# Attention scores in four 32-row groups of the PE array, with keys masked by head parity

### What does this kernel compute?

```python
# 8 tiles, 128 queries, 112 main keys + 16 extra (dca) keys, H = 16 heads of HD = 16
q = _ln((x @ Wq + bq).reshape(b, s1, H, HD), qn_w, qn_b)
k = _ln(kv[..., :HD], kn_w, kn_b)                # main keys
k_dca = _ln(kv_dca[:, :, 0], kn_dca_w, kn_dca_b)  # extra keys
ctx = _attn(qT, k, v)            # softmax(q k^T / sqrt(HD)) v, over the main keys
ctx_dca = _attn(qT, k_dca, v_dca)  # a softmax of its own over the extra keys
x = x + tanh(g_xattn) * ((ctx + ctx_dca) @ Wo + bo)
x = x + tanh(g_ffn) * ffn(_layernorm(x))         # expert retrieval, not touched
```

### Which lines change?

ScalarE writes the transposed keys twice, into `k2`: once with the rows of the even heads kept, once with those of the odd heads (scale and bias are multiplied by a parity of 0 or 1, made once at the start by VectorE). A score matmul then contracts over 32 rows, which hold two heads, against 256 columns (even copy, odd copy); the four row groups write to four banks. GpSimd's `diagonals` and the tile `k_diag` are gone. The scores of both head groups are now one block with one semaphore, so the second one moves ahead of `context`; on VectorE both `softmax_shift` move ahead of `take_context`, and on ScalarE the second `exps` moves ahead, into the step before. The heads lie in another order in the scores, and `context` puts them back.

```diff
+        k2 = area[:, 0:2 * G * P].rearrange("p (g a c) -> p g a c", g=G, a=2)
+        place = [(r, g, a) for r in range(RG) for g in range(G) for a in range(2)]
+        head_at = [g * HG + 2 * r + a for r, g, a in place]
...
-            def diagonals(t):
-
-                pool.wait_ge(s("k_t_ready"), 2 * (t + 1))
-                for g in range(G):
-                    reuse(pool, "scores_ready", G * t + (g + 1 - G))
-                    pool.tensor_tensor(k_diag[:, g, :, :], k_t[:, g, :].unsqueeze(1).broadcast_to([P, HG, P]),
-                                       head_mask[:, :].unsqueeze(2).broadcast_to([P, HG, P]), ALU.mult).then_inc(s("k_diag_ready"), 1)
...
-                reuse(act, "k_diag_ready", G * t)
-                act.activation(k_t[:, :, 0:MAIN], tk[:, :, 0:MAIN], ACT.Identity, scale=wb[:, 2:3], bias=wb[:, 3:4]).then_inc(s("k_t_ready"), 1)
-                act.activation(k_t[:, :, MAIN:P], tk[:, :, MAIN:P], ACT.Identity, scale=wb[:, 4:5], bias=wb[:, 5:6]).then_inc(s("k_t_ready"), 1)
-                reuse(act, "scores_ready", G * t)
+                if at(t, 0):
+                    act.wait_ge(s("wb_k_ready"), 1)
+                reuse(act, "scores_ready", t)
+                for a in range(2):
+                    act.activation(k2[:, :, a, 0:MAIN], tk[:, :, 0:MAIN], ACT.Identity, scale=wb_k[:, a, 0:1], bias=wb_k[:, a, 1:2]).then_inc(s("k2_ready"), 1)
+                    act.activation(k2[:, :, a, MAIN:P], tk[:, :, MAIN:P], ACT.Identity, scale=wb_k[:, a, 2:3], bias=wb_k[:, a, 3:4]).then_inc(s("k2_ready"), 1)
...
             def attention(t):
                 if there(t - 1):
                     take_ctx(t - 1)
-                if there(t):
-                    exps(t, 1)
                 if there(t + 1):
                     take_qk(t + 1)
...
                 if there(t + 1):
                     exps(t + 1, 0)
+                    exps(t + 1, 1)
...
                 if there(t + 1):
                     softmax_shift(t + 1, 0)
+                    softmax_shift(t + 1, 1)
                 if there(t):
                     take_context(t)
-                if there(t + 1):
-                    softmax_shift(t + 1, 1)
...
-            def scores(t, g):
+            def scores(t):
                 pe.wait_ge(s("q_t_ready"), t + 1)
+                pe.wait_ge(s("k2_ready"), 4 * (t + 1))
                 if at(t, 0):
                     pe.wait_ge(s("simw_ready"), 4)
-                pe.wait_ge(s("k_diag_ready"), G * t + g + 1)
-                reuse(pe, "prob_t_ready", G * t + (g + 1 - G))
-                for half in range(2):
-                    last = mm(bank[4 + 2 * g + half], q_t[:, g, :],
-                              k_diag[:, g, half * HG // 2:(half + 1) * HG // 2, :].rearrange("p h c -> p (h c)"), start=True, stop=True)
+                reuse(pe, "prob_t_ready", G * t)
+                for g in range(G):
+                    for r in range(RG):
+                        rows = slice(32 * r, 32 * (r + 1))
+                        last = mm(bank[4 + r][:, g * 2 * P:(g + 1) * 2 * P], q_t[rows, g, :], k2[rows, g, :, :].rearrange("p a c -> p (a c)"),
+                                  start=True, stop=True)
                 last.then_inc(s("scores_ready"), 1)
...
                 if there(t + 1):
-                    scores(t + 1, 0)
+                    scores(t + 1)
...
-                if there(t + 1):
-                    scores(t + 1, 1)
```

More of the change, by code:

```diff
@@ L83, in gated_xattn_peer_kernel @@
         wb = sb("wb", [P, 6])
+        parity = sb("parity", [P, 2])
+        wb_k = sb("wb_k", [P, 2, 4])
         bo_t = sb("bo_t", [P, D])
@@ L108, in mask_area @@
             return area[:, i * PAIRS * P // 2:(i + 1) * PAIRS * P // 2].bitcast(bf16).rearrange("p (a b) -> p a b", a=a)
-        k_diag = heads_area(0, H).rearrange("p (g h) c -> p g h c", g=G)
+        RG = P // 32
+        k2 = area[:, 0:2 * G * P].rearrange("p (g a c) -> p g a c", g=G, a=2)
+        place = [(r, g, a) for r in range(RG) for g in range(G) for a in range(2)]
+        head_at = [g * HG + 2 * r + a for r, g, a in place]
         shifted = heads_area(1, H)
@@ L126, in gated_xattn_peer_kernel @@
         q_t = area2[:, 3584:3840].rearrange("p (g c) -> p g c", g=G)
-        k_t = area2[:, 3840:4096].rearrange("p (g c) -> p g c", g=G)
         wret_sb = area4[:, 0:1024].rearrange("p (c n) -> p c n", n=P)
@@ L352, in _ @@
                                     base=0, pattern=[[-HD, HG]], channel_multiplier=1))
-            link(pool.affine_select(out=head_mask[:, :], in_=head_mask[:, :], compare_op=ALU.is_ge, fill=0.0,
-                                    base=HD - 1, pattern=[[HD, HG]], channel_multiplier=-1))
+            pool.affine_select(out=head_mask[:, :], in_=head_mask[:, :], compare_op=ALU.is_ge, fill=0.0,
+                               base=HD - 1, pattern=[[HD, HG]], channel_multiplier=-1).then_inc(s("head_mask_ready"), 1)
             link(pool.memset(side_mask[:, :], 1.0))
@@ L396, in attention @@
             def attention(t):
-                if there(t + 1):
-                    diagonals(t + 1)
                 if there(t - 1):
@@ L650, in _ @@
             dve.wait_ge(s("side_mask_ready"), 1)
+            dve.wait_ge(s("head_mask_ready"), 1)
+            link(dve.tensor_reduce(parity[:, :], head_mask[:, :].rearrange("p (r a) -> p a r", a=2), X, ALU.add))
+            dve.wait_ge(s("wb_in"), 16)
+            dve.tensor_tensor(wb_k[:, :, :], wb[:, 2:6].unsqueeze(1).broadcast_to([P, 2, 4]), parity[:, :].unsqueeze(2).broadcast_to([P, 2, 4]),
+                              ALU.mult).then_inc(s("wb_k_ready"), 1)
             link(dve.tensor_copy(v_ext[:, :, :, :, SUM].rearrange("p b h s -> p (b h) s"), side_mask[:, :].unsqueeze(1).broadcast_to([P, B * H, 2])))
@@ L690, in softmax_shift @@
                 sc = wide[:, g * HG * P:(g + 1) * HG * P].rearrange("p (h k) -> p h k", k=KEYS)
-                dve.wait_ge(s("scores_ready"), G * t + g + 1)
+                dve.wait_ge(s("scores_ready"), t + 1)
                 for side, c0, c1 in sides:
@@ L703, in take_context @@
                 pv = [bank[1 + g][:, 0:HG * 2 * (HD + 1)].rearrange("p (h s d) -> p h s d", h=HG, s=2) for g in range(G)]
+                dve.wait_ge(s("pv_ps"), G * (t + 1))
                 for g in range(G):
-                    dve.wait_ge(s("pv_ps"), G * t + g + 1)
                     last = dve.reciprocal(rsum[:, g * HG:(g + 1) * HG, :], pv[g][:, :, :, SUM])
@@ L974, in context @@
                 pe.wait_ge(s("v_ready"), 2 * min(t + 3, B) if isinstance(t, int) else 2 * (t + 3))
[L975 to L979, removed]
+                for u in range(G):
+                    pe.wait_ge(s("prob_t_ready"), G * t + u + 1)
+                    for n in range(u * HG, (u + 1) * HG):
+                        g, h = divmod(head_at[n], HG)
+                        last = mm(bank[1 + g][:, h * 2 * (HD + 1):(h + 1) * 2 * (HD + 1)], prob_t[:, n, :],
+                                  v_ext[:, bass.ds(t, 1), head_at[n], :, :].rearrange("p b s d -> p (b s d)"), start=True, stop=True)
                     last.then_inc(s("pv_ps"), 1)
```

### What does the profiler show before the change?

How to read it: one execution, slowest core, us unless ns; L and a number is a source line. 1 busy time by engine, 2 the same in 40 slices (tenths; PEclk the granted TensorE clock), 3 DMA queues, 4 the chain that set the end, 5 groups by cost and what they waited for, 6 DMA issues and landing times.

```text
span 440.2 us, 12418 instructions
## 1 busy us (share of the span) xinstructions
PE 374.6 (85%) x4765; PEld 314.2 (71%) x4780; DVE 351.5 (80%) x1179; ACT 212.8 (48%) x452; POOL 51.4 (12%) x57
## 2 busy tenths in 40 slices
PE   0839898989988997846799999899999999993996
PEld 0625666757766685826789799798898898882985
DVE  3798789779778335688987988989989989988770
ACT  1203452463463471462674764764764746744510
POOL 2453321430430400000000000000000000000000
PEclk9976989998998898886899999999999999998889
DMA  7205306000000000040500500500403205005000
GB/s 230 73 23 163 113 1 209 19 13 5 18 0 1 0 1 1 2 191 4 194 3 2 205 4 1 204 0 21 183 0 115 89 0 199 5 0 205 5 13 13
DMA packets 14659, 27.88 MB, mean 63 GB/s; under 512 B 4770, under 2 KB 12964, under 8 KB 13476
## 3 DMA queue, kind: packets, MB, share of 16 engines
q1 hardware_dynamic: 14628, 27.46, 17.9%
HBM read 26.28 MB, written 1.18 MB: 62 GB/s over the span
## 4 chain that ended last, share of the span: by engine, by line
DVE 39%; PE 35%; issue 14%; ACT 6%; DMA 3%; POOL 1%; DVEq 1%; SPq 1%; ACTq 0%; POOLq 0%
PE wide L1152 9%; PE wide L1133 6%; DVE wt_hi L877 6%; PE wide L961 4%; PE bank L978 3%; DVE qk_bits L674 3%; DVE pick L786 2%; DVE area L842 2%; DVE z_k L853 2%; DVE area L852 2%; DVE side_i L812 2%; PE bank L1133 2%; PE bank L1080 2%; PE bank L1161 2%; PE bank L926 2%
## 5 line engine op out<-in xcount | busy, mean ns | idle before, releaser
L1161 PE MATMUL bank<-up_sb,area 128*128 128x256 f32 x256 | 57.2, 382 | 0.7 <-ACT area L562 0.7
L1161 PEld LDWEIGHTS bank<-up_sb,area 128*128 128x128 f32 x256 | 48.0, 190 | 7.0 <-ACT area L562 0.8
L1152 PEld LDWEIGHTS wide<-wt_hi,area 128*128 128x128 bf16 x1536 | 40.5, 97 | 13.0 <-DVE wt_hi L877 8.0
L1152 PE MATMUL wide<-wt_hi,area 128*128 128x32 bf16 x1536 | 41.4, 178 | 8.4 <-DVE wt_hi L877 8.4
L523 ACT ACTIVATE area<-wide 128x512 bf16<-128x512 f32 x72 | 41.1, 600 | 9.0 <-PE wide L1101 6.9
L842 DVE TENSOR_TENSOR area<-lo_hi_k,iota_row 128x2048 bf16<-128x2048 bf16 x32 | 38.8, 1220 | 1.3 <-issue 1.3
L386 POOL TENSOR_TENSOR area<-area,head_mask 128x1024 f32<-128x1024 f32 x16 | 30.0, 1895 | 78.4 <-ACT area L434 78.4
L961 PE MATMUL wide<-area 128*128 128x512 f32 x64 | 37.9, 727 | 0.8 <-POOL area L386 0.5
L442 ACT ACTIVATE area<-area 128x1024 f32<-128x1024 f32 x16 | 16.9, 1057 | 43.2 <-DVE area L697 43.2
L1133 PE MATMUL wide<-area 128*128 128x32 bf16 x1152 | 31.7, 177 | 5.7 <-DVE area L827 5.5
L1133 PEld LDWEIGHTS wide<-area 128*128 128x128 bf16 x1152 | 30.3, 96 | 6.1 <-DVE area L827 5.8
(11 more groups left out here) (159 smaller groups left out, 736.7 us busy)
## 6 DMA issues: line engine op xcount, KB each, us to landing
area<-lo_scratch SPq DMA_DIRECT2D x8, 2048.0 KB, 7.3
up_sb<-up SPq DMA_DIRECT2D x1, 2048.0 KB, 9.2
x<-x SPq DMA_DIRECT2D x1, 1024.0 KB, 7.0
area<-x_t SPq DMA_DIRECT2D x8, 128.0 KB, 2.0
wup_sb<-w_up_t SPq DMA_DIRECT2D x1, 1024.0 KB, 5.1
down_sb<-down_t SPq DMA_DIRECT2D x1, 1024.0 KB, 5.0
out<-y_out SPq DMA_DIRECT2D x8, 128.0 KB, 6.8
area<-w_kv SPq DMA_DIRECT2D x1, 512.0 KB, 3.9
```

Of the source, the lines that this page charges most:

```text
L1152: last = mm(bank[scatter_bank[q]][:, j * 2 * EC:(j + 1) * 2 * EC], pick_k[:, pair, :], wt_hi[:, part, pair, :], start=part == 0, stop=part ...
L1161: last = mm(bank[2][:, 0:D], wt_e[:, c, :], up_sb[:, c, :], start=c == 0, stop=c == EC - 1)
```

### What were the times without the change?

| stretch of the profiled run, us | PE busy | DVE busy | ACT busy | POOL busy | granted PE clock |
|---|---|---|---|---|---|
| 30 to 60 | 26.66 | 24.31 | 10.42 | 7.49 | 0.76 |
| 74 to 90 (one step) | 14.15 | 13.18 | 7.72 | 4.64 | 1.00 |
| 90 to 106.3 (one step) | 16.02 | 13.31 | 7.72 | 4.59 | 0.90 |
| 106.3 to 122.5 (one step) | 14.29 | 13.49 | 7.72 | 4.59 | 1.00 |
| 122.5 to 138.7 (one step) | 14.31 | 13.30 | 7.72 | 4.59 | 1.00 |
| 138.7 to 155 | 14.74 | 8.59 | 7.06 | 4.52 | 0.79 |
| 175 to 440 (experts) | 232.81 | 224.45 | 144.56 | 0.81 | 0.95 |

### What was expected?

The prediction took VectorE's loop in the attention as the bound: 2.6 + 0.7 - 1.4 = 1.9 us per step, about 11 us over six, less gains in first and last steps, net about +9 us: 449 us, range 442 to 460 us.

### Faster or slower?

Change in run time: +5.6%.

The changed kernel takes 463.62 us (median of four runs, 462.94 to 464.47) against 438.68 us for the kernel before on the same chip: a ratio of 1.0555, 95% interval 1.0481 to 1.063. It is slower, as forecast, but by 25 us and not by 9, and 3.6 us above the upper end of the range.

The account below looks back on a forecast made before the run.

Parts of the forecast that it names:

- not by 9: Whole kernel: the forecast net loss, about +9 us, giving 449 us; slower by over 1% had chance 0.76.
- the upper end of the range: Whole kernel time: the forecast range was 442 to 460 us, so its upper end is 460 us.
- VectorE closes the loop: Attention, one step per tile of about 16.25 us: VectorE closes it; both softmax groups ahead of take_context add some 2.6 us.
- The second copy of the keys costs 0.7 us: Attention step: ScalarE writes the keys twice ahead of the squares, claimed to cost 0.69 us more.
- The end of GpSimd's masked keys gives back 1.4 us: Attention step: without GpSimd's 3.75 us of masked keys, VectorE's qk_bits falls from 1.60 to about 0.2 us.
- six steps: about 11 us: Attention: a loss of 1.9 us per step, over six steps, claimed to make about 11 us.
- The three terms: Attention step: 2.6 us softmax on the loop, plus 0.7 us second key copy, minus 1.4 us from qk_bits.
- would add to it: Attention: more idle time on TensorE may lower its granted clock and add to the loss; no size given.
- TensorE's shorter work to change almost nothing: Attention step: score matmuls may shrink from 3.8 us to one or two; TensorE ends ahead of VectorE, so almost no gain.
- The last steps: End of the attention, where keys and scores wait for GpSimd: claimed to gain about 1 us.
- the first ones: First attention steps, with no context yet: claimed to gain the 1.4 us or so without the loss.

### Why was the prediction right in direction and wrong in size?

**The main cause.** The changed kernel is slower (463.6 against 438.7 us) because two costs of about the same size joined the loop that sets the step: VectorE's second softmax group, 2.55 us per step, and the matmuls on that loop that TensorE now runs at half clock, 2.46 us. The granted clock fell from 1.00 to 0.67 in these steps; the forecast had the first cost and left out the second. With VectorE's order as before and GpSimd's keys gone, it is the shape of the score block that lowers the clock. One block of 32-row matmuls ahead of the context took 462.4 us (clock 0.66 to 0.70), the same split in two around the context 449.2 us (0.80), and split with 128-row matmuls, whose scores are then sums over heads, 436.6 us (0.89 to 1.00). These 26 us are the price of the new score block; about half goes with the merging and half with the rows, in that order of undoing. The second half was saved by giving TensorE more work. VectorE's new order is a cause of its own: put alone into the kernel before, it took 475.0 us, at a clock of 0.80 to 0.83.

**VectorE closes the loop, and moving the second softmax group ahead of the context adds 2.6 us to it: right.** The stretch from the first softmax group to the context grew from 2.61 to 5.16 us, and VectorE's wait ahead of the next bias grew from 0.44 to 4.8 us.

**The second copy of the keys costs 0.7 us: right.** ScalarE's squares start 1.84 us behind the first key operation, 1.14 us before: 0.70 us.

**The end of GpSimd's masked keys gives back 1.4 us: right, 1.54 us measured.** A small VectorE operation in the normalisation of queries and keys, qk_bits, fell from 1.60 to 0.17 us. The Trainium skill, "SBUF — State Buffer", section "Who interferes with whom", says that VectorE's tensor_scalar can use a port pair that it shares with GpSimd, and that the one that comes second is then blocked until the other's instruction ends. The trace agrees: before, qk_bits ended at 115.12 us and GpSimd's pair of instructions at 115.09.

**The step that failed: "six steps: about 11 us", with the clock left out of the sum.** The three terms give 2.6 + 0.7 - 1.4 = 1.9 us per step, and the traces show 2.55 + 0.70 - 1.54 = 1.71 us for them. But the step grew by 4.17 us. The missing 2.46 us are TensorE's work on the loop at half clock: 1.79 us for the queries and keys, 0.64 us for the output projection, 0.03 us for the turned context. The prediction named a lower clock only as something that "would add to it", without a size; it was worth more than the 1.71 us that were added up. It also expected TensorE's shorter work to change almost nothing, because TensorE ended ahead of VectorE. That work was part of what kept the clock: with the scores in two blocks and VectorE's order as before, 32 rows gave 449.2 us and 128 rows 436.6 us. Nor was there much room: in the one step before the change that had a clock of 0.90 (90 to 106.3 us), TensorE was already busy for 16.02 of 16.3 us. The last steps, where the prediction counted a gain of 1 us, lost 4.5 us; the first ones gained 1.3 us, as it said.

**Was it the order, then? Not by itself.** With VectorE's and ScalarE's order of before put back into the changed kernel, and nothing else, it took 462.4 us. The context then runs at half clock for 6.3 us, and VectorE waits 2.0 to 3.4 us for it: as much as the order had cost. In the changed order this slow context was hidden, since it ended at 118.2 us, just ahead of the end of VectorE's second softmax group (118.4 us). So the two causes cover each other, and undoing the order alone is worth 1 us. That undoing the clock alone would bring as little is not shown: in the changed order, unread matmuls that raised the clock in part brought 7 us (456.4 us). The order is harmful all the same, as the 475.0 us in the kernel before show, though there TensorE's second score block stayed behind the context and VectorE waited 1.47 us for it.

**That the clock and not the amount of work is what costs**, in the order of before, was shown by adding work: with the order put back, matmuls that nobody reads (3.4 us per step at full clock) brought 462.4 us down to 450.5 us, and the steps in which the clock stayed at 1.00 took 16.6 us. The Trainium skill, "TensorE: Matmul & The Clock Gate", section "What's actually happening", says that a monitor passes TensorE's clock at half or at full rate by how busy it has been. The traces agree: in the changed kernel's step the clock was 0.93 from the bias to the scores and 0.52 from the context to the next bias, and the 0.67 of the whole step is a mean of the two. Such a mean does not rank kernels. With 128-row matmuls in one block the clock was higher than 0.67 and the kernel no faster: 465.7 us at 0.83 to 0.87 in the order of before, 480.5 us at 0.80 to 0.82 in the changed one. By their rows, what counts is which matmuls on the loop meet the lower level, and how long the others are.

**What stays open.** Which of the waits or short blocks of a step tips the clock was not separated further than order, block and rows. A kernel at full clock in the changed order was not obtained, so its 18.0 us per step (16.25 + 1.71) is a sum and not a measurement.

### What carries over to other kernels?

Before shortening an engine's work because it is off the critical path, look at what else that work does: on TensorE it can be part of what keeps the clock at 2.4 GHz (449.2 us became 436.6 us when the score matmuls were made longer), and the half clock is then paid by every matmul on the path. Put the granted clock into the sum as a term of its own, at the durations that the trace shows at the lower level (here queries at 2.04 in place of 1.10 us). And when undoing one part of a change brings nothing, undo two: putting the order back alone brought 1 us, and 128-row matmuls in one block, on top of that, nothing (465.7 us), but with the block split as well the kernel took 436.6 us.

### What did the runs show of the hardware that was not expected?

- The clock fell without a long wait. In the changed kernel's steps TensorE waited at most 1.24 and 1.4 us at a time and showed 17.78 of 20.42 us busy, and was at 0.67. With the order put back and unread matmuls in its waits, it showed no wait from 74.3 to 91.2 us, and the clock still fell within the context block, which took 4.15 us there and 3.76 us in the next step, at a clock of 1.00; the unread matmuls behind it took 3.29 us and then 1.97.
- Four row groups with a bank each do run side by side for float32: the eight score matmuls of a tile took 1.15 us in 32-row groups and 3.72 us over 128 rows, a factor of 3.2. The Trainium skill, "TensorEngine Tiling (Array Packing)", section "Key Properties", says that different tiles of the array can run matmuls in parallel, and the trace agrees.
- Leaving GpSimd's keys out is worth something once the clock is held: with the order of before and two blocks of 128 rows (scores summed over heads), the step was 15.30 us at full clock against 16.25 us, and the kernel 436.6 us against 440.3 us.
